# The matmuls for the row maxima run at half height, two heads in the two halves of the array

## What was changed

The maxima's scores come from 64-row matmuls. The 64 rows are 8 of the 9 combinations of parts (the product of the two smallest parts is left out). Heads are taken in pairs: the even head of a pair lies on partitions 0 to 63, the odd head on 64 to 127, so one tile of `max_bank` holds two heads (or four, when a query block has at most 256 keys), the even ones in its first bank and the odd ones in its second. Causal query blocks with more than 512 keys are cut into runs of at most 512 keys, reduced separately, and joined by one minimum of the negated maxima. The mask of all heads of a bank is one matmul with a broadcast mask. The new rows are loaded from DRAM into `qk_split`, whose contents have been stored by then, with 12 further DMA issues for each half group. At the start of a stage the store of the second batch entry comes before the loads of the second group and before the row maxima of the first.

```diff
--- before.py
+++ after.py
@@ -88,11 +88,13 @@
             steps.append((m[0], m[1], m[2], m[3], n == 0, n == len(mine) - 1, m[4]))
     maxes = []
     for qb in range(TPB):
-        k0 = max(0, (qb - 1) * P) if local else 0
-        nk = (qb + 1) * P - k0
-        per = 1 if nk > 512 else 2 if nk > 256 else 4
-        for j in range(0, G, per):
-            maxes.append((qb, tuple(range(j, j + per)), k0, nk))
+        k_end = (qb + 1) * P
+        runs = [(max(0, (qb - 1) * P), k_end)] if local else [(k, min(k + CH, k_end)) for k in range(0, k_end, CH)]
+        for k0, k1 in runs:
+            nk = k1 - k0
+            mask = nk if local else P if k1 == k_end else 0
+            for pairs in ((0, 1),) if nk <= 256 else ((0,), (1,)):
+                maxes.append((qb, pairs, k0, nk, mask))
     tiles = [[(j,) if s[3] > 256 else (j, j + 1) for j in range(0, G, 1 if s[3] > 256 else 2)]
              for s in steps]
     nt = sum(len(t) for t in tiles)
@@ -117,7 +119,7 @@
 
         width = [s[3] if k_first <= k < k_end else 0 for k, s in enumerate(steps)]
         width[k_first] += at_first
-        weight = [0 if e == "a" else maxes[e][3] * len(maxes[e][1]) for e in events[:-1]]
+        weight = [0 if e == "a" else maxes[e][3] * len(maxes[e][1]) * 2 for e in events[:-1]]
         by_step, done, k = [[] for _ in steps], 0, 0
         for e, w in zip(events, weight):
             while done / sum(weight) >= sum(width[:k + 1]) / sum(width):
@@ -183,6 +185,9 @@
         PR = sb("probs", [P, 2 * G, CH])
         UT = sb("pv_t", [P, GROUPS * S])
         nmax = sb("neg_max", [P, G, TPB])
+        nmax_low = sb("neg_max_low_keys", [P, G, TPB // 2])
+        QM = [QKP[:, 0, 0:2, b * S:(b + 1) * S] for b in range(2)]
+        KM = [QKP[:, 1, 0:2, b * S:(b + 1) * S] for b in range(2)]
         HQ = TPB // 2
         nmax2 = sb("neg_max_parts", [P, 2, P // (G * HQ), G, HQ], BF16)
         nrow = [sb(f"neg_max_rows{i}", [2 * G * HQ, P], BF16) for i in range(2)]
@@ -351,6 +356,7 @@
                 s.vst = sem(name + "_v_staged")
                 s.mfull, s.mfree = sem(name + "_max_bank_full"), sem(name + "_max_bank_free")
                 s.nmax, s.rows = [sem(f"{name}_neg_max{i}") for i in range(2)], [sem(f"{name}_neg_max_rows{i}_stored") for i in range(2)]
+                s.joined = sem(name + "_neg_max_joined")
                 s.sfull = sem(name + "_score_bank_full")
                 s.exp, s.pvstep, s.evac = sem(name + "_exp"), sem(name + "_pv_step"), sem(name + "_pv_read")
             return s
@@ -391,22 +397,20 @@
 
             def max_tile(par, n, base):
 
-                qb, heads, k0, nk = plan.maxes[n]
+                qb, pairs, k0, nk, m = plan.maxes[n]
                 slot = plan.slot[n]
-                bank = mx[slot % MAX_RING]
                 pe.wait_ge(s.mfree, base + slot + 1)
-                stride = 1024 // len(heads)
-                for u, j in enumerate(heads):
-                    at = u * stride
-                    for k in range(0, nk, 512):
-                        w = min(512, nk - k)
-                        mm = nc.tensor.matmul(bank[:, at + k:at + k + w], QA[par][0:MROW, qb // HQ, j, qb % HQ * P:(qb % HQ + 1) * P],
-                                              KA[par][0:MROW, j, k0 + k:k0 + k + w], start=(at + k) % 512 == 0,
-                                              stop=False, skip_group_check=True)
-                    m = nk if plan.local else P
-                    mm = nc.tensor.matmul(bank[:, at + nk - m:at + nk], idb[:, :],
-                                          mask_n[:, mask_n.shape[1] - m:], start=False, stop=True,
-                                          skip_group_check=True)
+                bank = mx[slot % MAX_RING][:, :].rearrange("p (e i k) -> p e i k", e=2, i=len(pairs))
+                for u, i in enumerate(pairs):
+                    for e in range(2):
+                        rows = slice(e * BD, (e + 1) * BD)
+                        mm = nc.tensor.matmul(bank[:, e, u, 0:nk], QM[par][rows, i, qb * P:(qb + 1) * P],
+                                              KM[par][rows, i, k0:k0 + nk], start=u == 0, stop=m == 0,
+                                              skip_group_check=True)
+                for e in range(2 if m else 0):
+                    mm = nc.tensor.matmul(bank[:, e, :, nk - m:nk], idb[:, :],
+                                          mask_n[:, None, mask_n.shape[1] - m:].broadcast_to([P, len(pairs), m]),
+                                          start=False, stop=True, skip_group_check=True)
                 mm.then_inc(s.mfull, 1)
 
             def max_rows(half, base, group):
@@ -490,7 +494,7 @@
                         if not more:
                             early(k)
 
-            LOADS = 6 * 16
+            LOADS = 18 * 16
             ring_events(plan.alone, 0, 0, LOADS)
             for m in range(len(plan.tiles[0])):
                 score_tile(0, 0, m, 0, 0)
@@ -1070,16 +1074,20 @@
                             src = mx[plan.slot[e] % MAX_RING][:, :].bitcast(BF16)
                             v.tensor_copy(nrow[half][:, :], src[0:2 * G * HQ, 0:P]).then_inc(s.mfree, 1)
                             continue
-                        qb, heads, k0, nk = plan.maxes[e]
-                        nh, slot = len(heads), plan.slot[e]
+                        qb, pairs, k0, nk, _ = plan.maxes[e]
+                        slot = plan.slot[e]
                         dve.wait_ge(s.mfull, base + slot + 1)
-                        src = mx[slot % MAX_RING][:, :].rearrange("p (h k) -> p h k", h=nh)
-                        v.tensor_reduce(nmax[:, heads[0]:heads[0] + nh, qb], src[:, :, 0:nk], AX.X, ALU.max,
-                                        negate=True).then_inc(s.mfree, 1)
+                        src = mx[slot % MAX_RING][:, :].rearrange("p (e i k) -> p e i k", e=2, i=len(pairs))
+                        dst = nmax_low[:, :, qb - HQ] if not plan.local and qb >= HQ and k0 == 0 else nmax[:, :, qb]
+                        dst = dst.rearrange("p (i e) -> p e i", e=2)[:, :, pairs[0]:pairs[0] + len(pairs)]
+                        v.tensor_reduce(dst, src[:, :, :, 0:nk], AX.X, ALU.max, negate=True).then_inc(s.mfree, 1)
                         if e in (plan.second - 1, len(plan.maxes) - 1):
                             half = int(e >= plan.second)
                             at = slice(half * HQ, (half + 1) * HQ)
                             dve.wait_ge(s.mfree, base + slot + 1 + MAX_RING)
+                            if half and not plan.local:
+                                v.tensor_tensor(nmax[:, :, at], nmax[:, :, at], nmax_low[:, :, :], ALU.min).then_inc(s.joined, 1)
+                                dve.wait_ge(s.joined, group + 1)
                             v.tensor_copy(nmax2[:, half, 0, :, :], nmax[:, :, at]).then_inc(s.nmax[half], 1)
                             dve.wait_ge(s.nmax[half], group * 2 + 1)
                             v.tensor_tensor(nmax2[:, half, 1, :, :], nmax[:, :, at], nmax2[:, half, 0, :, :],
@@ -1356,6 +1364,16 @@
                         sp.dma_start(scratch[w, b, :, blk, :, :],
                                      QKP[:, w, blk % PARTS, b * S:(b + 1) * S]).then_inc(s.stored, 16)
 
+            def load_max_rows(par, half, b, h0):
+
+                t = slice(half * (S // 2), (half + 1) * (S // 2))
+                for r0, n, q_blk, k_blk in ((0, PARTS, 0, 1), (PARTS, PARTS, 0, 2), (2 * PARTS, PARTS - 1, 0, 0)):
+                    for w, dst, blk in ((0, QM[par], q_blk), (1, KM[par], k_blk)):
+                        for e in range(2):
+                            src = scratch[w, b, h0, blk:blk + n, :, t].rearrange("(i e) a d t -> e (a d) i t", e=2)
+                            at = e * BD + r0 * HD
+                            sp.dma_start(dst[at:at + n * HD, :, t], src[e]).then_inc(s.load[par][half], 16)
+
             def load(par, half, b, h0):
 
                 t = slice(half * (S // 2), (half + 1) * (S // 2))
@@ -1377,15 +1395,17 @@
             plan = PLAN_A if s is sa else PLAN_F
             store(0)
             sp.wait_ge(s.stored, n_store)
-            for par in range(2):
-                for half in range(2):
-                    load(par, half, 0, slice(par * G, (par + 1) * G))
+            for half in range(2):
+                load_max_rows(0, half, 0, slice(0, G))
+                load(0, half, 0, slice(0, G))
+            store(1)
+            sp.wait_ge(s.stored, B * n_store)
+            for half in range(2):
+                load_max_rows(1, half, 0, slice(G, 2 * G))
+                load(1, half, 0, slice(G, 2 * G))
             rows(0, 0, 0)
             rows(0, 1, 0)
-            store(1)
-            for b in range(B):
-                if b:
-                    sp.wait_ge(s.stored, B * n_store)
+            for b in range(B):
                 first = 0 if b else 2
                 with sp.Fori(0, (hg - first) // 2) as i:
                     for par in range(2):
```

(2 more changed lines are left out.)

## What the kernel has to compute

```python
# windowed: allowed = (dist > 0) & (dist <= 128), dist = query - key
scores = jnp.einsum('bhnqd,bhnkd->bhnqk', qb, kb) * scale      # hd = 8
scores = jnp.where(allowed, scores, NEG)
attn = jax.nn.softmax(scores, axis=-1)
out = jnp.einsum('bhnqk,bhnkd->bhnqd', attn, vb)
# causal blocks
a = jnp.einsum('bhqd,bhkd->bhqk', q, k) * hd ** (-0.5)
mask = jnp.triu(jnp.ones((s, s), dtype=bool), 1)
a = jax.nn.softmax(jnp.where(mask, -1000000000.0, a), axis=-1)
out = jnp.einsum('bhqk,bhkd->bhqd', a, v)
```

## The kernel as it stood

| | |
|---|---|
| time, median of 3 runs | 1080.92 us (1078.14 to 1083.13) |
| span of the profiled execution | 1082.3 us |
| TensorE matmul busy | 937.4 us, 87% |
| TensorE weight load busy | 524.3 us, 48% |
| VectorE busy | 687.1 us, 63% |
| ScalarE busy | 524.2 us, 48% |
| GpSimd busy | 98.9 us, 9% |
| DMA queue q1 | 46.30 MB, 15.6% of 16 engines |

### One profiled run, no edit

How to read it: one execution, slowest core, us unless ns; L and a number is a source line. 1 busy time by engine, 2 the same in 40 slices (tenths; PEclk the granted TensorE clock), 3 DMA queues, 4 the chain that set the end, 5 groups by cost and what they waited for, 6 DMA issues and landing times.

```text
span 1082.3 us, 20154 instructions
## 1 busy us (share of the span) xinstructions
PE 937.4 (87%) x7261; PEld 524.3 (48%) x7261; DVE 687.1 (63%) x1269; ACT 524.2 (48%) x1017; POOL 98.9 (9%) x115
## 2 busy tenths in 40 slices
PE   1898999998458899999999899467899999999988
PEld 0486666665433344443444577343343444443467
DVE  7974644545876876667764346767776866667152
ACT  1431445454131466665666544132356666666752
POOL 9600000001430000000000000022000000000010
PEclk9867999999675999999999989686799999999999
DMA  5320422110041301110010000006221111110001
GB/s 166 108 59 1 123 60 76 44 46 2 0 132 34 101 24 45 45 45 22 22 45 2 1 1 1 1 9 158 64 60 31 33 29 45 44 44 1 2 1 39
DMA packets 49685, 47.80 MB, mean 44 GB/s; under 512 B 8744, under 2 KB 43216, under 8 KB 49488
## 3 DMA queue, kind: packets, MB, share of 16 engines
q1 hardware_dynamic: 47744, 46.30, 15.6%
q10 hardware_dynamic: 1872, 0.55, 0.3%
HBM read 32.80 MB, written 13.63 MB: 43 GB/s over the span
## 4 chain that ended last, share of the span: by engine, by line
PE 69%; DVE 20%; ACT 5%; issue 4%; DMA 1%; POOL 1%; SPq 0%; DVEq 0%; ACTq 0%
PE pv_bank L461 17%; PE score_bank L441 13%; PE max_bank L403 12%; DVE neg_max L1077 10%; PE score_bank L445 5%; PE max_bank L407 4%; PE max_bank L655 2%; ACT probs L785 2%; PE score_bank L663 2%; PE max_bank L511 2%; DVE normed L1020 1%; PE score_bank L519 1%; DVE stats L996 1%; PE max_bank L534 1%; DVE qk_rest L1042 1%
## 5 line engine op out<-in xcount | busy, mean ns | idle before, releaser
L785 ACT ACTIVATE probs<-score_bank 128x512 f32<-128x512 f32 (+2 forms) x784 | 393.8, 554 | 310.9 <-PE score_bank L445 218.0
L1077 DVE TENSOR_REDUCE neg_max<-max_bank 128x4 f32<-128x1024 f32 (+7 forms) x416 | 417.8, 1046 | 167.5 <-PE max_bank L407 166.9
L403 PE MATMUL max_bank<-k_rows,q_rows 96*128 96x256 bf16 (+3 forms) x1024 | 263.9, 327 | 38.8 <-DVE neg_max L1077 29.6
L441 PE MATMUL score_bank<-q_rows,k_rows 98*128 98x512 bf16 (+3 forms) x1056 | 281.2, 313 | 8.1 <-ACT probs L785 6.3
L461 PE MATMUL pv_bank<-probs,v_group 128*32 128x512 f32 (+3 forms) x2112 | 206.7, 463 | 0.3
L441 PEld LDWEIGHTS score_bank<-q_rows,k_rows 98*128 98x128 bf16 x1056 | 99.5, 99 | 171.9 <-ACT probs L785 85.7
L403 PEld LDWEIGHTS max_bank<-k_rows,q_rows 96*128 96x128 bf16 x1024 | 92.3, 101 | 129.5 <-DVE neg_max L1077 74.5
L407 PE MATMUL max_bank<-causal_n,ident_b 128*128 128x128 bf16 x512 | 109.7, 228 | 0.0
L445 PE MATMUL score_bank<-causal_t,ident_b 128*128 128x128 bf16 x512 | 101.2, 223 | 0.0
L1441 POOL COPY v_group<-v_all 128x288 f32 (+1 forms) x24 | 11.7, 494 | 635.3 <-PE pv_bank L461 623.8
L407 PEld LDWEIGHTS max_bank<-causal_n,ident_b 128*128 128x128 bf16 x512 | 52.0, 102 | 34.5 <-issue 6.8
(11 more groups left out here) (260 smaller groups left out, 893.2 us busy)
## 6 DMA issues: line engine op xcount, KB each, us to landing
q_rows<-qk_parts SPq DMA_DIRECT2D x144, 96.0 KB
k_rows<-qk_parts SPq DMA_DIRECT2D x144, 96.0 KB
qk_parts<-qk_split SPq DMA_DIRECT2D x48, 256.0 KB, 3.6
b_qkv_w<-L_attn_b_w_qkv SPq DMA_DIRECT2D x1, 1536.0 KB, 10.3
x<-L_attn_a_x SPq DMA_DIRECT2D x2, 512.0 KB, 5.6
out<-x SPq DMA_DIRECT2D x4, 256.0 KB, 2.3
q_rows<-neg_max_rows SPq DMA_DIRECT2D x48, 8.0 KB
b_out_w<-L_attn_b_w_out SPq DMA_DIRECT2D x1, 512.0 KB, 11.3
```

Of the source, the lines that this page charges most:

```text
L403: mm = nc.tensor.matmul(bank[:, at + k:at + k + w], QA[par][0:MROW, qb // HQ, j, qb % HQ * P:(qb % HQ + 1) * P], KA[par][0:MROW, j, k0 + k ...
L441: mm = nc.tensor.matmul(bank[:, at:at + nq], KA[par][:, j, kb * P:(kb + 1) * P], QA[par][:, c, j, q0 - c * CH:q0 - c * CH + nq], start=u = ...
L785: nc.scalar.activation(PR[:, half + heads[0]:half + heads[0] + nh, 0:nq], st[n % ST_RING][:, 0:nh * nq].rearrange("p (h q) -> p h q", h=nh ...
L1077: v.tensor_reduce(nmax[:, heads[0]:heads[0] + nh, qb], src[:, :, 0:nk], AX.X, ALU.max, negate=True).then_inc(s.mfree, 1)
```

## Measured

The kernel now needs 12.9% more time.

The kernel takes 1222.12 us (1218.51 to 1224.11) where the kernel before, four runs beside it, took 1080.48: a ratio of 1.129, 95% interval 1.125 to 1.133. The prediction was 1056 us.

What follows compares the result with a forecast made beforehand. TensorE was taken as the limit, with VectorE close behind in part of each causal group. Sum: 1081 - 40 - 11 + 16 + 12 = 1058 us; predicted 1056 us, 8 times in 10 between 1015 and 1095 us.

Steps and rivals of the forecast that it cites:

- the extra loads of the steady groups: Additional row loads in the steady groups: claimed to hide, with nothing charged for them in the sum.
- The start of a stage: First group's row maxima queue behind second store and second group's loads: 6 us later scores per causal stage, 12 us.
- its row: Profile row before the change, read as the second batch entry's store at 320 to 330 us, DMA 82% busy.
- The overlap: Two heads' maxima matmuls stream side by side, halving TensorE's time there: 40 us causal, about 11 us windowed.
- changing the height of the array: Half-height to full-height changes twice a tile, estimated 40 ns a tile: 16 us given back over 24 groups.
- 2.5 us a group: Gain per causal group from halved maxima matmuls, out of 3.3 us, as VectorE lets most through; times 16, 40 us.
- standing close behind TensorE: While the next group's maxima are made in causal stages, VectorE is busy 10.1 of 12 us, TensorE 11.4.
- The strongest way to the other side: Halves do not overlap or height changes drain the array; switches, late starts, twice the loads: 1100 us; slower: 0.20.

## Looking back

### Why the prediction was wrong

**The main cause: the issues of the additional loads, one after the other on the sync engine's queue.** The prediction put the extra loads of the steady groups at nothing ("hide"), without a reason. That step failed. A half group needs 18 DMA issues instead of 6, 0.3 to 0.4 us each and single ones longer: 7.5 to 9.2 us of queue time in four half groups of f0 (444 to 501 us) instead of 2.4. At the end of a group the last load lands another 2.9 us after its issue, while TensorE wants the rows some 7 us after the group's end (455.5 to 462.4 us in f0). With all loads and their order but the old matmuls the kernel took 1230.05 us against 1083.66; with the new matmuls and none of the additional loads it took 1068.49. With the additional loads cut to a third of their bytes it took 1179.58 us if the issues stayed 18 and 1098.26 us if they fell to 10. So 81 us go with eight issues a half group at equal bytes; the last 42.5 us of the loss go with the bytes or with the shorter issue of a short DMA, and which of the two stays open. The additional loads in the loop over the steady groups are worth 106 us (1116.5 to 1222.1).

**What the prediction did not count.** It read the share of the DMA engines and counted neither issues nor their time on the queue. The bytes rose only from 46.30 to 71.49 MB, but the count of loads from 288 to 864. Spans of a group, from the copies of the values that GpSimd makes once a group (means of five), show it: 36.7 us in f0 and 37.3 in f1, against 33.0 before and 32.3 with the new matmuls but without the additional loads; in the windowed stage 27.9 us against 20.3 and 19.8. The windowed stage loses most, and its groups are the shortest.

**About a third of that loss is matmuls that ran longer, part of the time at the lower clock.** Five groups of the windowed stage, first with the change, then with the new matmuls but without the additional loads:

```profile
core 0: us, PE busy (x) PEld busy (x) DVE busy (x) ACT busy (x) POOL busy (x), PEclk, DMA share, GB/s
130.86:270.15 139.29, 107.66 (x970) 49.83 (x970) 51.52 (x70) 49.43 (x102) 2.26 (x5) 0.87 0.31 82
```

```profile
120.73:219.72 98.99, 93.13 (x971) 46.89 (x972) 50.74 (x70) 49.43 (x102) 2.28 (x5) 1.00 0.23 63
```

TensorE waited 26.5 us for loads in the first stretch, and the same matmuls were busy 14.5 us longer, at a mean granted clock of 0.87 instead of 1.00, so partly at the lower level of 1.2 GHz. Over these and five groups each of f0 and f1 the spans grew by 87 us, TensorE waited 59 us for loads, and its matmuls were busy 30 us longer, where the granted clock was 0.87, 0.96 and 0.94 and had been 1.00. No run separates the clock from the waits.

**The start of a stage: right in kind, four times too small.** The prediction gave 12 us, 6 in each causal stage, for the row maxima queueing behind the second store and the second group's loads. The new start without the loads in the loop took 1116.5 us against 1068.49 without both, 48 us. In the changed kernel's f0 the second store and the wait for it took 9.2 us (379.7 to 388.9), and the 36 issues after it, another 15.6 us (388.9 to 404.4). The prediction also misread its row: the DMA share of 82% at 320 to 330 us was no store but the loads of the first two groups, issued from 315.3 to 325.4 us; the second store was issued only from 357.8 us, after the DMAs of both row maxima (the first line spans the two and the wait between them):

```profile
333.13 24.26 SPq L1373 DMA_DIRECT2D q_rows<-neg_max_rows  x2
357.76 5.78 SPq L1356 DMA_DIRECT2D qk_parts<-qk_split  x8
```

So the loads of two groups, 24 issues, held the queue for 10 us even before. In f0 the first score came 32.0 us after the first matmul for the maxima, with the new start alone as in the changed kernel, against 11.8 with the new matmuls and the order of before, and the granted clock was 0.50 over all of the 32 us. As forecast, this delay is absent in the windowed stage: its first score comes 11.3 us after its first matmul for the maxima, 11.8 before.

**The overlap: it happens, and pays almost nothing.** The prediction was that two half-height matmuls stream side by side, worth 51 us in the three stages, less 16 us for changing the height of the array at 40 ns a tile, a figure that no row bore. The changes cost 0.11 us each, up to two a tile. Over 16 groups of 20 tiles and 8 of 8 tiles that is 384 tiles, up to 384 x 0.22 = 84 us. Half of 18,432 score columns in 16 groups and half of 7,680 in 8, at 0.213 us for 512, is 74 us. The two nearly cancel: with full-height matmuls that can't overlap, all else equal, the kernel took 1073.6 us, with overlapping ones 1068.49, and the two intervals (0.989 to 0.995 and 0.982 to 0.993 of the kernel before) meet. Group by group the overlap saves 0.46 us in f0 (161.56 us for five groups against 163.86, both at a granted clock of 1.00), where 2.5 us a group were forecast; the first groups of f0 and f1 gave back some 4 us of it, at a lower mean clock (0.920 over the whole run against 0.938). Some 9 of the 15 us gained by the new matmuls and their tiles came without any overlap. The mis-sized term is the change of height, by a factor of five.

**VectorE** was named as standing close behind TensorE, and that held: with the new matmuls and none of the additional loads it is busy 10.93 of 12 us in the part of a causal group in which maxima are made (391 to 403 us), where it was 10.12. Whether it would cap a cheaper overlap was not tried.

**The strongest way to the other side** was told as halves that do not overlap or drain the array, late starts and twice the loads, at 1100 us. It named the drain, the starts and the loads, and gave 122 us less than the 1222 us measured.

### What to carry to other kernels

Count the DMA issues of a change on the queue that makes them, at the duration that one has in the trace (mostly 0.3 to 0.42 us for a load here), and lay them between the event that frees the buffer and the first reader; a low share of the DMA engines says nothing of it. A queue that serves its issues in order makes a small urgent transfer wait for all that stand before it. Between full-height neighbours each pair of half-height matmuls of 512 columns saves 0.21 us and gives it back in two changes of 0.11 us. By these prices it would pay only where several pairs stand together; no run here tried that. An engine that waits can also lose more than the wait: the matmuls behind the waits ran in part at the lower clock.

### What the runs showed of the hardware

- One issue of a load on the sync engine's queue mostly takes 0.30 to 0.42 us, and nothing else is issued meanwhile: the additional loads took a median of 358 ns at 32 or 48 KB and 288 ns at 16 KB, single ones up to 1.87 us, for which no run shows the cause. The loads of 96 KB had medians of 344 and 368 ns beside them, so bytes alone do not set it.
- The Trainium skill's page "Trainium Kernel Development and Optimization", Key Constraints, says that issuing from several engines saves only the sequencer's issue time. Here eight issues a half group at equal bytes were worth 81 us; a second issuing queue was not tried.
- A change between half-height and full-height matmuls costs 0.11 us in the stream, and so does one from the value matmuls (four column strips) to full height: with every matmul for the maxima at full height, two scores of 512 columns take 0.54 us behind value matmuls, and 0.43 behind a full-height matmul.
- Two half-height matmuls of 512 columns that lie in the two halves of the array, and write different banks, take 0.32 us with one change of height in it, so 0.21 us by themselves, as long as one.
- In stretches in which TensorE waited for loads again and again the granted clock was 0.87 to 0.96, where it was 1.00 without these waits.
